# Spectral convolution, second stage: issuing both halves of a weight pair together, ahead of the row stores and loads

**Profile.** One profiled execution on the slowest core, in us unless ns is written; L12 is line 12 of the kernel. 1 busy time (PEld: TensorE's weight loads), 2 busy tenths in 40 slices (PEclk: granted clock), 3 DMA queues, 4 the chain that ended last, 5 costly groups with the idle time before them and its releaser, 6 DMA issues.

```text
span 589.9 us, 12932 instructions
## 1 busy us (share of the span) xinstructions
PE 458.0 (78%) x4992; PEld 402.2 (68%) x4992; DVE 366.7 (62%) x673; ACT 379.3 (64%) x994; POOL 327.3 (55%) x329
## 2 busy tenths in 40 slices
PE   0799999999999999999999957949940299139860
PEld 0787888888888888888888736848840288138850
DVE  3559767867876796688675606338860087308870
ACT  1888878888797888878888665737750078218400
POOL 3276697678669766966886995606030543073000
PEclk9999999999999999999999967869995599759975
DMA  8901668768866876786597549975798997982886
GB/s 358 386 2 56 181 189 236 191 169 239 237 181 181 241 186 227 186 242 177 177 229 179 166 142 183 241 293 108 225 233 235 203 272 159 246 219 108 164 267 142
DMA packets 42668, 118.75 MB, mean 201 GB/s; under 512 B 3568, under 2 KB 36336, under 8 KB 36464
## 3 DMA queue, kind: packets, MB, share of 16 engines
q1 hardware_dynamic: 42608, 117.93, 74.0%
HBM read 67.58 MB, written 50.33 MB: 200 GB/s over the span
## 4 chain that ended last, share of the span: by engine, by line
PE 40%; DVE 17%; DMA 11%; SPq 11%; ACT 9%; issue 7%; POOL 2%; POOLq 0%; DVEq 0%
PE bank L584 9%; PE bank L597 7%; DVE rows L468 7%; SPq L262 5%; ACT fbuf L419 5%; PE bank L570 4%; PE bank L615 4%; PE bank L616 4%; PE bank L647 3%; PE bank L645 3%; SPq L274 3%; DVE rows L542 2%; SPq L242 2%; DVE row L468 2%; PE bank L670 2%
## 5 line engine op out<-in xcount | busy, mean ns | idle before, releaser
L419 ACT ACTIVATE fbuf<-bank,mb 128x128 f32<-128x128 f32 x512 | 158.6, 492 | 19.7 <-PE bank L584 17.9
L455 ACT ACTIVATE bd<-spec 32x256 f32<-32x256 f32 x256 | 107.5, 420 | 98.7 <-PE bank L647 95.2
L468 DVE TENSOR_TENSOR rows<-bank,rows 128x512 f32<-128x512 f32 x104 | 115.0, 1176 | 40.9 <-PE bank L570 40.9
L584 PEld LDWEIGHTS bank<-const,bd 128*128 128x128 f32 x1024 | 128.0, 195 | 17.4 <-issue 14.3
L584 PE MATMUL bank<-const,bd 128*128 128x128 f32 x1024 | 135.1, 279 | 2.5 <-ACT fbuf L419 2.5
L378 POOL TENSOR_TENSOR ubuf<-fbuf,mb 128x512 f32<-128x512 f32 x64 | 82.1, 1283 | 44.0 <-issue 40.8
L570 PE MATMUL bank<-const,ubuf 128*128 128x128 f32 x512 | 80.0, 290 | 15.2 <-DVE rows L468 10.9
L570 PEld LDWEIGHTS bank<-const,ubuf 128*128 128x128 f32 x512 | 66.0, 195 | 27.0 <-issue 26.9
L379 POOL TENSOR_TENSOR ubuf<-fbuf,mb 128x512 f32<-128x512 f32 x64 | 82.0, 1281 | 0.0
L326 POOL TENSOR_SCALAR bd<-rows 128x512 f32<-128x512 f32 x52 | 60.7, 1168 | 29.6 <-PE bank L584 24.1
L474 DVE BATCH_NORM_STATS2 mb<-rows 128x6 f32<-128x256 f32 x208 | 70.9, 442 | 8.3 <-DMA rows<-x_in_dram 8.3
(11 more groups left out here) (70 smaller groups left out, 783.1 us busy)
## 6 DMA issues: line engine op xcount, KB each, us to landing
out_dram<-rows SPq DMA_DIRECT2D x13, 1024.0 KB, 7.6
low_rows<-rows SPq DMA_DIRECT2D x104, 128.0 KB
rows<-x_in_dram SPq DMA_DIRECT2D x9, 1024.0 KB
rows<-x_in_dram SPq DMA_DIRECT2D x18, 512.0 KB
rows<-x_in_dram SPq DMA_DIRECT2D x4, 2048.0 KB
rows<-w_dram SPq DMA_DIRECT2D x16, 512.0 KB, 9.7
ubuf<-low_rows SPq DMA_DIRECT2D x4, 2048.0 KB, 8.3
rows<-low_rows SPq DMA_DIRECT2D x4, 2048.0 KB, 9.3
```

What stands on the lines that cost most here:

```text
L419: last = nc.scalar.activation(F[:, 1:FW, ch], a_bank[g % 2][:, c * H:(c + 1) * H], ACT.Copy, scale=rstd[:, par * C + ch:par * C + ch + 1])
L455: last = nc.scalar.activation(BD[v % BDN][part, :, :, to * B:(to + 1) * B], sn[part, s, u * KQ:(u + 1) * KQ], ACT.Copy)
L468: nc.vector.tensor_tensor(rows, t_bank[m % 2][:, :].rearrange("p (c w) -> p c w", w=W), rows, ALU.add).then_inc(added, 1)
L584: last = nc.tensor.matmul(a_bank[g % 2][:, c * H:(c + 1) * H], XC[g % NXC][:, c, :], along_h, start=True, stop=True)
```

**Old kernel.**

- time, median of 3: 593.63 us
- profiled execution: 591.65 us, its span 589.9 us
- busy over the span: PE 458.0, PEld 402.2, ACT 379.3, DVE 366.7, POOL 327.3 us
- moved by DMA: 118.75 MB, mean 201 GB/s
- PE busy in 380 to 395, 395 to 410, 410 to 425, 425 to 440 us: 7.09, 14.05, 14.07, 9.35 us
- PE busy in 440 to 455, 455 to 470, 470 to 485, 485 to 500 us: 0.00, 2.02, 14.10, 14.41 us
- PE busy in 500 to 515, 515 to 530, 530 to 545, 545 to 560 us: 3.75, 4.58, 14.63, 13.25 us
- PE busy in 560 to 575, 575 to 590 us: 9.08, 0.00 us
- granted clock, 440 to 455, 455 to 470, 515 to 530 us: 0.52, 0.50, 0.53

**Task.**

```python
# x: (16, 128, 128, 32) float32; w1, w2: (32, 32, 32, 32, 2)
def conv(x, w1, w2):
    xc = jnp.transpose(x, (0, 3, 1, 2))
    scale = jnp.sqrt(H * W)
    ft = jnp.fft.rfft2(xc, axes=(-2, -1)) / scale
    w1c = w1[..., 0] + 1j * w1[..., 1]
    w2c = w2[..., 0] + 1j * w2[..., 1]
    ft = ft.at[:, :, :m1, :m2].set(einsum('bctq,dctq->bdtq', ft[:, :, :m1, :m2], w1c))
    ft = ft.at[:, :, -m1:, :m2].set(einsum('bctq,dctq->bdtq', ft[:, :, -m1:, :m2], w2c))
    return jnp.transpose(jnp.fft.irfft(ft, n=W, axis=-1) * scale, (0, 2, 3, 1))

x = x + conv(group_norm(x), w1, w2)      # m1 = m2 = 32, one channel per group
```

**Change tried.** In SyncE's loop, pair 2 was loaded in two halves, one behind the exchange of rows (store of step n - 1, load of step n + 1) at n = 1 and one behind that at n = 2; pair 3 likewise at n = 3 and n = 4. Now both halves of pair 2 are issued at n = 1 and both of pair 3 at n = 3, in front of that exchange. The condition is the same as it was: the mixing of the odd step n has ended, so that the pair's buffers are free. The number and the size of the transfers stay as they were.

```diff
             load_rows(0)
             load_rows(1)
             for n in range(NI):
+                if n % 2 == 1 and n + 3 < NI:
+                    sp.wait_ge(mixed, MIXES * (n + 1))
+                    for s in range(2):
+                        load_weights((n + 3) // 2, s)
                 if n >= 1:
                     store_rows(n - 1)
                     if n + 1 < NI:
                         sp.wait_ge(l_out[(n - 1) % 2], 16 * 2 * G4 * ((n - 1) // 2 + 1))
                         load_rows(n + 1)
-                r = (n + 3) // 2
-                if n >= 1 and r < NI // 2:
-                    sp.wait_ge(mixed, MIXES * (2 * r - 2))
-                    load_weights(r, (n + 1) % 2)
             store_rows(NI - 1)
```

**Estimate beforehand.** The prediction took SyncE's ordered queue and the transfers behind it as the bound. Step 6, no longer waiting for weights, moves everything behind it forward some 24 us: 593.6 - 24 = about 570 us, range 561 to 580.

**After the run.** New time over old: 0.9638, so faster.

The kernel takes 572.38 us (median of four runs, 568.77 to 573.91) against 592.86 us before (four runs, 591.89 to 595.65): a ratio of 0.9638, with a 95% interval of 0.9581 to 0.9696, or some 20.5 us. The profiled execution has a span of 572.1 us against 589.9, and the mean granted clock of TensorE is 0.932 against 0.914. Nothing was removed: 118.75 MB are moved in both. The execution profiled after is the slowest of its four (573.91 us), and the one profiled before took 591.65 us, so the two traces lie 17.7 us apart where the medians lie 20.5.

What follows compares the result with a forecast made beforehand.

Steps and rivals of the forecast that it cites:

- Ordered queue as the bound: Second half of the mixing steps: SyncE's ordered queue and the transfers behind it bound the kernel; GpSimd idled 21.24 and 26.11 us.
- Step 4: Mixing with pair 2's weights: starts near 453 us, not 468, though row step 2 lands near 444 instead of 427.
- Row step 4 as the last comer: Row load that arrives last before step 6: lands at 492 us, its corrections end near 502, against 506.2 before.
- Steps 5 and 6: Step 6 mixes near 501 us, where it had waited until 525.4; everything behind moves forward some 24 us.
- The way to the other side: Exchanges of rows each slowed by eight microseconds or more: delayed rows hold steps 3 and 5, kernel ends near 601 us.

**Why the change made the kernel faster, and why the prediction was right.**

In what follows, pair 2 is the weights of steps 4 and 5, pair 3 those of steps 6 and 7, and row step n the rows that belong to step n, which VectorE corrects while TensorE mixes step n + 1.

**The main cause.** Before the change, the second half of pair 2 and of pair 3 was issued behind two exchanges of rows (each a store of 2 MB, a wait until it had landed, a load of 2 MB), and the last such half reached GpSimd at 520.5 us, so TensorE could not begin step 6 before 525.4. Issued together with the first half it is there at 478.3 us, and step 6 begins as soon as step 5 is through, at 503.7 us; the corrections of row step 5 start at 512.3 us and not at 535.2, 22.95 us earlier. That this is the gain, as far as these runs can tell, is shown by the kernel in which only pair 3 was moved: it took 572.92 us against 592.05, with the 32.0 us wait for pair 2 still in it. It is the two halves standing together that pays most of it: with both pairs issued together but behind the exchange of rows, the kernel took 575.0 us, and whether the place in front adds anything stays open.

**Ordered queue as the bound: right.** The prediction took SyncE's queue for the limit, where a load of rows is late by what stands ahead of it. With an eighth of the weights of pairs 2 and 3 transferred and the rest left out, the two waits for late rows, 11.10 and 18.95 us, vanished and the kernel took 539.63 us. The Trainium skill, in "DMA: Bandwidth & Descriptors", section "Queues, rings and completion order", says that each DMA engine consumes the descriptors of its ring in ring order; the traces agree as far as they reach: the store of row step 0 took 13.9 us from its first issue until the next load could be issued before the change (404.10 to 417.95), and 15.7 with eight transfers of weights issued just ahead of it (417.54 to 433.26). The rest of the delay is SyncE's own order: the load of row step 2, issued at 417.95 us before and used at 427.12, was issued at 433.26 and used at 441.75.

**Step 4: right in direction, and worth nothing.** It was forecast that row step 2 would arrive near 444 us instead of 427 (it did at 441.75) and that step 4 would still start near 453 (it did at 450.7, against 468.0 before). Row step 3 was corrected 17.0 us sooner. But row step 4 then came at 495.54 us, against 495.74 in the kernel before: a step of the mixing that runs ahead waits at its next row. Moving pair 2 alone does gain 10.8 us, since it pulls the second half of pair 3 forward as well; with pair 3 moved, it adds nothing that can be told.

**Row step 4 as the last comer: right, 3.5 us too early.** The sum of issuing, waiting and loading gave 492 us; the row came at 495.54. Two errors partly cancelled. The first burst of weights was taken for 20 us, and the store behind it could be issued after 15.2; by the prediction's own rows two halves would have been 17.2, since 17.8 less 9.2 is 8.6 and not 9 to 10.5. The three exchanges of rows were taken for 13.9 us each and took 15.7, 16.4 and 15.3 (417.54 to 433.26, 433.26 to 449.61, 471.51 to 486.85), and the second burst took 21.9 (449.61 to 471.51). The start was 1.5 us later and the last load 0.5 shorter.

**Steps 5 and 6: right, one microsecond less.** Some 24 us were forecast for all that is behind step 6, and 22.95 were measured at row steps 5 and 6. Step 6 itself began 21.7 us sooner (503.71 against 525.42; near 501 was forecast). The other 1.2 us came from the clock, as the prediction had thought possible: from the start of step 6 to the first correction of row step 5 it took 9.80 us before, where TensorE had stood for 21.67 us and the granted clock was still 0.50 between 526 and 528 us, and 8.56 after, at 1.00 between 504 and 508.

**What was missed: step 7.** The forecast moved everything behind step 6 forward as a block. In the profiled execution, the slowest of the four, 5.0 us of that were lost again: from the first corrections of row step 6 to the second group it took 3.27 us before (551.61 to 554.88) and 8.27 after. TensorE's timeline of the changed kernel shows the place, a matmul of the mixing that waited for nothing that the profile records:

```profile
532.71 0.37 PE L647 MATMUL bank<-rows,bd 128*64 128x64 f32 x1 [2.99 <-issue]
```

and its windows (from:to, us, then busy time and instructions of PE, PEld, DVE, ACT, POOL, granted clock, DMA share, GB/s) show what came behind:

```profile
528.00:532.00 4.00, 1.72 (x40) 1.46 (x38) 2.73 (x3) 2.85 (x7) 0.00 (x0) 0.97 1.05 305
532.00:537.00 5.00, 4.29 (x54) 4.18 (x56) 0.76 (x2) 0.00 (x0) 0.00 (x0) 0.50 0.52 72
```

There are three microseconds of pause, and after them the granted clock is at 0.50, the level of 1.2 GHz, for five microseconds; the kernel before had 1.00 at that place. The other two microseconds are put down to this as an estimate: in the kernel with only pair 3 moved the pause was 1.05 us, the clock stayed at 1.00, and 1.3 us were lost. With nothing lost, 592.86 - 22.95 would give 569.9 us, the forecast's 570; the median is 2.5 us above that. What the three faster executions lost at this place no trace shows.

**The way to the other side: did not happen.** Exchanges slowed by eight microseconds each were the condition; they took 15.7, 16.4 and 15.3 us against 13.9, at most 2.5 more.

**What to carry to other kernels.**

In an ordered queue, ask of each transfer what its consumer waits for last and what is issued ahead of it; a transfer whose buffer is free long before its use must not stand behind a pair of store and load that has to wait for the store's end. Then follow what is pushed back: an earlier start of one step is worth nothing if the next step's data come through the same queue at the same time as ever, and the gain is what the last of the chained waits gives, here some 23 us at row step 5 out of two waits of 53.7 us in all. Where several moves are made together, move each alone: of the two here one gained 19.1 us and the other 10.8, both together 20.5.

**What the runs showed of the hardware beyond that.**

Short pauses of TensorE for which the profile names only "issue" were not expected. At the same place of step 7, counted from the first corrections of row step 6 to the second group, the kernel before and the one with pair 2 alone moved took 3.27 us each; the whole change took 8.27, the pairs together behind the exchange 8.25, an eighth of the weights 7.16 and pair 3 alone 4.56. In the four that paused, the load of row step 6 had been issued 2.1 to 3.4 us ahead of the store of row step 5, and both were under way; in the two that did not, it had been issued 17 us or more ahead and had long landed. The difference in load is small: over the four microseconds around the place the profile's DMA share was 1.04 to 1.10 in the four and 0.90 and 0.91 in the two. It is larger in the mixing of step 2, where the two kernels with pair 2 in front of the exchange paused 1.95 and 1.99 us with a DMA share of 1.23 between 410 and 416 us, and the other four, with 0.84 to 0.94, did not. A high share alone brings no pause: between 465 and 480 us the changed kernel had 1.21, and TensorE was busy for 14.46 of the 15 us. So at the same place the kernels with the higher load paused, one trace each; that instructions are fetched through the same DMA engines and were held up is only argued. The Trainium skill, in "Runtime: NRT & Kernel Launch", section "Instruction fetch mechanics", has each sequencer fetch its instructions with a DMA queue of its own in blocks of 16 KiB, at a cost that is mostly hidden. The page of the changed kernel's profile does list two instruction queues, with 60 packets and 0.82 MB, and the pause of 2.99 us would be a case in which it was not hidden. But three of these packets fall in the ten microseconds around that place (528 to 538 us), and three also in the kernel before, which did not pause there (551 to 561 us), so no run here ties a packet to a pause.
